# State-space stage: a carried recurrence, a logistic weight and an earlier list of live states

### Which function is being tuned?

```python
def _selective_scan(u, delta, A, Bm, Cm, Dv):
    dA = jnp.einsum('bld,dn->bldn', delta, A)
    dB_u = jnp.einsum('bld,bld,bln->bldn', delta, u, Bm)
    shifted = jnp.concatenate([dA[:, 1:], jnp.zeros_like(dA[:, :1])], axis=1)
    e = jnp.exp(jnp.flip(jnp.cumsum(jnp.flip(shifted, axis=1), axis=1), axis=1))
    x = jnp.cumsum(dB_u * e, axis=1) / (e + 1e-12)
    y = jnp.einsum('bldn,bln->bld', x, Cm)
    return y + u * Dv
...
xc = jax.nn.swish(causal_conv(x_int) + conv_b)      # x_int, res: halves of x @ W_in
dl, Bm, Cm = jnp.split(xc @ W_x, [DT_RANK, DT_RANK + N_STATE], axis=-1)
delta = jax.nn.softplus(dl @ W_dt + b_dt)
A = -jnp.exp(A_log)
y = _selective_scan(xc, delta, A, Bm, Cm, D_param) * jax.nn.swish(res)
return y @ W_out
```

### Which lines change?

A state is now computed with the recurrence x[l] = x[l-1] e[l] + (u delta B)[l], in which e = exp(A delta) of the token, by one scan whose multiplier is e; e is zero at each sequence's first token. The factor e_sum / (e_sum + 1e-12) becomes sigmoid(A S - ln 1e-12), which is multiplied by C. The product of u delta and B moves from GpSimd to VectorE, where it takes the place of the product with e; GpSimd keeps one product of a state. The small correction of the softplus' logarithm moves from GpSimd to VectorE, in another form. The list of live states is made from the last token's delta, ahead of the scans for S, which come between its steps and behind it. Two chunks are in work in place of three, the double buffers of S, Y and the list go, and u has two in place of three. The run-time loop has one level for the first four states and two more for others, in place of three levels.

```diff
-        STEPS = range(-3, CHUNKS + 1)
+        STEPS = range(-2, CHUNKS + 1)
 
         def live_states(eng, ch, body):
 
-            row = todo_i[:, ch % 2]
+            row = todo_i[:]
             eng.wait_ge(s["todo_ready"], ch + 1)
             count = eng.value_load(row[0:1, NS:NS + 1], min_val=0, max_val=NS)
             done = eng.value_load(row[0:1, NS + 1:NS + 2], min_val=0, max_val=NS * CHUNKS)
-            with eng.Fori(0, NS // GROUP ** 2) as far:
-                with eng.If(far * GROUP ** 2 < count):
-                    with eng.Fori(0, GROUP) as mid:
-                        with eng.If((far * GROUP + mid) * GROUP < count):
-                            with eng.Fori(0, GROUP) as near:
-                                k = (far * GROUP + mid) * GROUP + near
-                                with eng.If(k < count):
-                                    body(row, k, done)
+            with eng.Fori(0, GROUP) as near:
+                with eng.If(near < count):
+                    body(row, near, done)
+            with eng.If(count > GROUP):
+                with eng.Fori(1, NS // GROUP) as mid:
+                    with eng.If(mid * GROUP < count):
+                        with eng.Fori(0, GROUP) as near:
+                            k = mid * GROUP + near
+                            with eng.If(k < count):
+                                body(row, k, done)
...
             def products(ch):
                 def one(row, k, done):
-                    state = pool.value_load(row[0:1, bass.ds(k, 1)], min_val=0, max_val=NS - 1)
-
-                    kit.hold(pool, s["e_ready"], done + k + 1)
-                    pool.tensor_copy(acol[:], A[:, bass.ds(state, 1)]).then_inc(s["acol_ready"], 1)
-                    kit.hold(pool, s["b_in"], (done + k + 1) * 16)
-                    pool.tensor_tensor(Bb[:], u[:, ch % 3], Bb[:], ALU.mult).then_inc(s["t_ready"], 1)
                     kit.hold(pool, s["c_in"], (done + k + 1) * 16)
-                    kit.hold(pool, s["r_ready"], done + k + 1)
-                    pool.tensor_tensor(r[:], r[:], Cb[:], ALU.mult).then_inc(s["rc_ready"], 1)
-                    kit.hold(pool, s["rc_ready"], done + k + 1)
+                    kit.hold(pool, s["w_ready"], done + k + 1)
+
+                    kit.hold(pool, s["t_ready"], done + k + 1)
+                    kit.hold(pool, s["wc_free"], done + k + 1)
+                    pool.tensor_tensor(wc[:], w[:], Cb[:], ALU.mult).then_inc(s["wc_ready"], 1)
+                    kit.hold(pool, s["wc_ready"], done + k + 1)
                     pool.sem_inc(s["c_free"], 1)
 
-                need(pool, "du_ready", ch + 1)
                 live_states(pool, ch, one)
                 pool.sem_inc(s["todo_read"], 1)
 
-            def residue(n):
-
-                for p in range(PIECES):
-                    need(pool, "ey_ready", n * PIECES + p + 1)
-                    pool.tensor_scalar(rest[:], ey[:, two(p)], 1.0, -1.0, ALU.add, ALU.add)
-                    pool.drain()
-                    pool.tensor_tensor(rest[:], ey[:, two(p)], rest[:], ALU.subtract)
-                    pool.drain()
-                    need(pool, "lw_ready", n * PIECES + p + 1)
-                    pool.tensor_tensor(lw[:, two(p)], lw[:, two(p)], rest[:], ALU.add).then_inc(s["rest_ready"], 1)
-                    pool.drain()
-
             for ch in STEPS:
-                if there(ch + 3):
-                    roots(ch + 3)
+                if there(ch + 2):
+                    roots(ch + 2)
                 if there(ch):
                     products(ch)
-                if there(ch + 2):
-                    residue(ch + 2)
 
         @block.scalar
         def _(act):
@@ -1525,18 +1508,23 @@
             act.wait_ge(s["consts"], 2)
             act.activation(A[:], A[:], ACT.Exp).then_inc(s["consts"], 1)
 
+            def logs(n):
+                for p in range(PIECES):
+                    need(act, "ey_read", n * PIECES + p + 1)
+                    act.activation(lw[:, two(p)], lw[:, two(p)], ACT.Ln).then_inc(s["lw_ready"], 1)
+
             def skip_term(n):
 
+                need(act, "yg_ready", n * PIECES)
+                need(act, "u_out", (n + 1) * PIECES)
+                act.activation(Y[:], u[:, n % 2], ACT.Copy, scale=chan[:, 6:7]).then_inc(s["y_ready"], 1)
+
+            def convolved(n):
+
                 need(act, "yg_ready", (n - 1) * PIECES)
-                need(act, "u_out", (n + 1) * PIECES)
-                act.activation(Y[:, n % 2], u[:, n % 3], ACT.Copy, scale=chan[:, 6:7]).then_inc(s["y_ready"], 1)
-
-            def convolved(n):
-
-                need(act, "yg_ready", (n - 2) * PIECES)
                 for p in range(PIECES):
                     need(act, "conv_done", n * PIECES + p + 1)
-                    act.activation(u[:, n % 3, two(p)], ps_c[p][:], ACT.Silu, bias=chan[:, 4:5]).then_inc(s["u_out"], 1)
+                    act.activation(u[:, n % 2, two(p)], ps_c[p][:], ACT.Silu, bias=chan[:, 4:5]).then_inc(s["u_out"], 1)
 
             def gates(n):
                 for p in range(PIECES):
@@ -1566,16 +1554,14 @@
 
             def powers(ch):
                 def one(row, k, done):
-                    kit.hold(act, s["acol_ready"], done + k + 1)
+                    state = act.value_load(row[0:1, bass.ds(k, 1)], min_val=0, max_val=NS - 1)
 
                     kit.hold(act, s["e_free"], done + k + 1)
-                    act.activation(e[:], S[:, ch % 2], ACT.Exp, scale=acol[:]).then_inc(s["e_ready"], 1)
-                    act.drain()
-
-                    kit.hold(act, s["r_free"], done + k + 1)
-                    act.activation(r[:], e[:], ACT.Ln, bias=tiny[:])
-                    act.drain()
-                    act.activation(r[:], r[:], ACT.Exp, scale=-1.0).then_inc(s["r_ready"], 1)
+                    act.activation(e[:, :, 1:LEN], delta[:, :, 1:LEN], ACT.Exp, scale=A[:, bass.ds(state, 1)]).then_inc(s["e_ready"], 1)
+
+                    need(act, "delta_free", ch + 1)
+                    kit.hold(act, s["c_free"], done + k + 1)
+                    act.activation(w[:], S[:], ACT.Sigmoid, scale=A[:, bass.ds(state, 1)], bias=guard[:]).then_inc(s["w_ready"], 1)
 
                 live_states(act, ch, one)
                 act.sem_inc(s["todo_read"], 1)
@@ -1588,48 +1574,47 @@
                     act.activation(xt[:, n % 3, q, :, 3:LEN + 3], ps_t[:], ACT.Copy).then_inc(s["xt_out"], 1)
 
             def sizes(n):
+
+                act.drain()
                 for p in range(PIECES):
                     need(act, "dt_done", n * PIECES + p + 1)
-                    need(act, "rest_ready", (n - 1) * PIECES + p + 1)
                     need(act, "delta_free", n)
                     act.activation(ey[:, two(p)], ps_z[p % 2][:], ACT.Abs, bias=chan[:, 5:6])
                     act.activation(delta[:, two(p)], ps_z[p % 2][:], ACT.Relu, bias=chan[:, 5:6]).then_inc(s["z_out"], 1)
                     act.drain()
-                    act.activation(ey[:, two(p)], ey[:, two(p)], ACT.Exp, scale=-1.0).then_inc(s["ey_ready"], 1)
-                act.drain()
-                for p in range(PIECES):
-                    act.activation(lw[:, two(p)], ey[:, two(p)], ACT.Ln, bias=1.0).then_inc(s["lw_ready"], 1)
+                    act.activation(ey[:, two(p)], ey[:, two(p)], ACT.Exp, scale=-1.0)
+                    act.drain()
+                    act.activation(lw[:, two(p)], ey[:, two(p)], ACT.Identity, bias=1.0).then_inc(s["ey_ready"], 1)
 
             for ch in STEPS:
+                if there(ch):
+                    logs(ch)
+                    skip_term(ch)
                 if there(ch + 1):
-                    skip_term(ch + 1)
-                if there(ch + 2):
-                    convolved(ch + 2)
+                    convolved(ch + 1)
                 if there(ch):
                     gates(ch)
-                if there(ch + 2):
-                    mixes(ch + 2)
+                if there(ch + 1):
+                    mixes(ch + 1)
                 if there(ch):
                     powers(ch)
-                if there(ch + 3):
-                    tokens(ch + 3)
                 if there(ch + 2):
-                    sizes(ch + 2)
+                    tokens(ch + 2)
+                if there(ch + 1):
+                    sizes(ch + 1)
...
 
-            def sums(n):
+            def sizes(n):
+                for p in range(PIECES):
+                    need(dve, "ey_ready", n * PIECES + p + 1)
+                    dve.scalar_tensor_tensor(ey[:, two(p)], lw[:, two(p)], -1.0, ey[:, two(p)], ALU.add, ALU.subtract).then_inc(s["ey_read"], 1)
+                dve.drain()
+                for p in range(PIECES):
+                    dve.tensor_tensor(delta[:, two(p)], delta[:, two(p)], ey[:, two(p)], ALU.subtract)
+                if there(n - 1):
+                    add(n - 1)
+                dve.drain()
+                for p in range(PIECES):
```

(157 more changed lines are left out.)

### What did one profiled run look like?

How to read it: one execution, slowest core, us unless ns; L and a number is a source line. 1 busy time by engine, 2 the same in 40 slices (tenths; PEclk the granted TensorE clock), 3 DMA queues, 4 the chain that set the end, 5 groups by cost and what they waited for, 6 DMA issues and landing times. The chain is left out here.

```text
span 3826.5 us, 67415 instructions
## 1 busy us (share of the span) xinstructions
PE 2544.0 (66%) x17436; PEld 1645.3 (43%) x17436; DVE 2059.1 (54%) x4833; ACT 1304.6 (34%) x2512; POOL 1787.9 (47%) x1767
## 2 busy tenths in 40 slices
PE   2555559996888886999999963444313433189980
PEld 1333338886666662333333321222112323088880
DVE  2222223332788884666666647788775887211114
ACT  0111113322566662444444444555532111022220
POOL 6777730000333332333333225665551677577772
PEclk9777779998899998999999986666655555565565
DMA  1111110000100003000000001111210000154444
GB/s 28 24 25 24 25 22 11 11 12 19 31 12 0 0 1 127 0 0 0 0 0 0 0 15 75 68 66 57 87 55 24 22 26 25 42 133 125 129 120 133
DMA packets 195656, 150.69 MB, mean 39 GB/s; under 512 B 123383, under 2 KB 167701, under 8 KB 190451
## 3 DMA queue, kind: packets, MB, share of 16 engines
q1 hardware_dynamic: 118364, 91.32, 8.1%
q0 software_dynamic: 30720, 29.62, 3.3%
q10 hardware_dynamic: 46487, 28.82, 2.6%
HBM read 105.09 MB, written 46.73 MB: 40 GB/s over the span
## 5 line engine op out<-in xcount | busy, mean ns | idle before, releaser
L168 POOL DMA_INDIRECT gath<-in_emb,rows_now x384 | 396.3, 1032 | 128.5 <-issue 128.5
L2279 POOL DMA_INDIRECT ys_dram<-y,to x320 | 314.6, 983 | 128.9 <-issue 84.2
L1015 POOL TENSOR_TENSOR hid<-up,wide 126x512 f32<-126x512 f32 (+1 forms) x96 | 121.4, 1265 | 476.5 <-PE ps_d L1288 451.6
L1191 ACT ACTIVATE gate<-ps_g 128x512 f32<-128x512 f32 (+2 forms) x352 | 210.0, 597 | 373.4 <-PE ps_u L1260 284.1
L1945 POOL DMA_INDIRECT xs_dram<-rows,slot_now x256 | 265.5, 1037 | 114.5 <-issue 113.3
L1260 PE MATMUL ps_u<-xw,w 64*128 64x512 f32 x512 | 279.7, 637 | 0.0
L1259 PE MATMUL ps_g<-flt,w 64*128 64x512 f32 x512 | 279.4, 636 | 0.1
L1124 DVE TENSOR_TENSOR hid<-ps_u,gate 128x512 f32<-128x512 f32 x256 | 173.3, 687 | 161.0 <-ACT gate L1191 131.7
L2260 DVE CAST to<-x 128x4 uint32<-128x4 f32 x80 | 14.7, 184 | 327.8 <-DMA ys_dram<-y,to 324.8
L406 POOL COPY yt<-YT 128x128 f32 x64 | 18.5, 289 | 367.3 <-PE ps_vg L480 328.4
L293 PE MATMUL ps_t<-ident,ys 128*128 128x128 f32 x64 | 17.4, 428 | 234.2 <-DVE ys L244 234.2
(11 more groups left out here) (399 smaller groups left out, 7481.0 us busy)
## 6 DMA issues: line engine op xcount, KB each, us to landing
Bb<-bc_dram SPq DMA_DIRECT2D x16, 1024.0 KB, 4.7
Cb<-bc_dram SPq DMA_DIRECT2D x16, 1024.0 KB, 6.5
w<-in_moe_w ACTq DMA_DIRECT2D x160, 96.0 KB
w<-in_moe_w SPq DMA_DIRECT2D x160, 96.0 KB
xs_dram<-pad SPq DMA_DIRECT2D x8, 1320.0 KB, 15.2
x<-xs_dram SPq DMA_DIRECT2D x80, 132.0 KB, 2.5
bc_dram<-bc ACTq DMA_DIRECT2D x32, 256.0 KB, 2.0
got<-ys_dram SPq DMA_DIRECT2D x16, 512.0 KB, 5.2
```

Of the source, the lines that this page charges most:

```text
L168: pool.indirect_dma_start(gath[:, b, n, t, :], None, a[f"emb{n + 2}"], bass.IndirectOffsetOnAxis(ap=rows_now[:, b, n, t:t + 1], axis=0), b ...
L1015: pool.tensor_tensor(hid[r, j], up[r, j], wide_s[r, j], ALU.mult).then_inc(s["hid_p"], 1)
L1191: act.activation(gate[r, j % 4], ps_g[r, (j + b) % 2], ACT.Silu).then_inc(s["gated"], 1)
L2279: pool.indirect_dma_start(ys.rearrange("p t d -> (p t) d"), bass.IndirectOffsetOnAxis(ap=to[:, b, t:t + 1], axis=0), y[:, b, t, :], None, ...
```

### What were the times without the change?

| | |
|---|---|
| time, median of 3 | 3831.87 us |
| profiled execution, own time | 3828.29 us |
| its span | 3826.5 us |
| TensorE busy / mean granted clock | 2544.0 us (66%) / 0.775 |
| VectorE busy | 2059.1 us (54%) |
| ScalarE busy | 1304.6 us (34%) |
| GpSimd busy | 1787.9 us (47%) |
| in 2228 to 2950 us, VectorE, ScalarE, GpSimd, TensorE | 521.26, 350.13, 373.98, 269.32 us |
| live states, all 8 chunks | 16 |

### What was expected?

The prediction took stages in series to bound the kernel, with VectorE busiest in the state-space stage. From 3832 us it took 43 (6 us a chunk over seven) and 47 (earlier first product), giving 3742 us, range 3700 to 3785.

### What happened to the run time?

New time over old: 0.9703, so faster.

The changed kernel takes 3714.48 us (median of four runs, 3712.31 to 3719.66) where the kernel before took 3830.27 us in the same comparison. The ratio is 0.9703, with a 95% interval of 0.9689 to 0.9717: faster by 3.0%, or 116 us. The forecast was 3742 us, a gain of 90 us.

The account below looks back on a forecast made before the run.

Parts of the forecast that it names:

- VectorE bounds the stage and time off it is time off the kernel: State-space stage: VectorE is the busiest engine, and shortening this stage, in series with others, shortens the kernel one for one.
- One wide GpSimd product a state instead of two takes 8 us a chunk off VectorE: State loop, two live states a chunk: one GpSimd product fewer each takes away 2 x 4.1 = 8 us; scans near 8.9 us.
- The softplus correction off GpSimd is worth 4 us a chunk: State-space stage: with the softplus correction off GpSimd, VectorE is disturbed about 4 us less.
- The shorter loop gives back 2.6 us a chunk, 18 us over the seven chunks of the sum: Loop over live states: the shorter loop gives back about half of the 5.19 us before the gated product.
- Eight new 512-wide operations a chunk on VectorE cost 5.5 us: State-space stage: VectorE gains eight 512-wide operations a chunk, costing about 5.5 us.
- A wait of 3 us a chunk for the list of live states: VectorE waits some 3 us for the list, its transpose now standing behind the next chunk's mixing products.
- ScalarE's table loads stay hidden: ScalarE in the state-space stage: its table loads add no time to the kernel.
- The feared case: Shallower pipeline: ScalarE's work stands end to end with VectorE's preparation, chunks cost 88 us, kernel 3860 us; slower 0.04.
- The first product comes 47 us earlier, by the shallower pipeline: Start of the state-space stage: one chunk of preparation instead of two precedes the first state product, putting it 47 us earlier.

### Why the gain came out larger than forecast

The kernel took 3714.5 us, 116 us less than before, where 90 us less was forecast. The main cause is that VectorE and GpSimd shut each other out in these operations, and GpSimd now has less to do: it is busy for 164 us of the state-space stage, after 373. This is about 61 us of the gain. With the product of u delta and B alone moved to VectorE the kernel took 3799.6 us, 28 us less, although VectorE had 37 us more to do; with the softplus correction alone left out on GpSimd it took 3794.7 us, 33 us less. The second cause is the shorter run-time loop over the live states: with the three-level loop put back the changed kernel took 3751.2 us, 37 us more. The two edits on GpSimd's work and the loop, together in the kernel before, gave 3722.3 us, 106 us less, with the pipeline of three chunks, the logarithm and exponential and the old order of list and scans still in place.

One term of this is not a gain by itself. Leaving the correction out saved 33 us, but the changed kernel still makes it, on VectorE, for about 37 us net. What pays for that is the recurrence, which takes one wide product a state off VectorE (16 x 2.29 = 37 us). Both figures are reckoned from the rows; neither part was run by itself.

Point by point, as the prediction had it:

- **VectorE bounds the stage and time off it is time off the kernel**: right. Its busy time fell by 107.5 us, its idle time stayed (197 and 199 us), and the stage went from 708.3 to 597.1 us. But busy time alone does not tell it: with GpSimd's product let go earlier VectorE was busy for 56 us more in a stage of the same length, since the same delay shows as idle time or as a longer operation.
- **One wide GpSimd product a state instead of two takes 8 us a chunk off VectorE**: right in size. Moved alone, the product of u delta and B saved 28 us net of 37 us of new work, so some 65 us of delay went, which is 8 us a chunk. The operation that pays was wrong: I expected scans of 8.9 us; they stayed at 4.42, and GpSimd's product ran behind the scan, so that VectorE waits 4.45 us ahead of the next product. The sum is the same.
- **The softplus correction off GpSimd is worth 4 us a chunk**: right, 33 us over eight chunks with it left out.
- **The shorter loop gives back 2.6 us a chunk, 18 us over the seven chunks of the sum**: too small; 37 us measured, over eight. I took half of the 5.19 us of idle time ahead of the gated product away by judgement; 3.7 us of it went, 30 us in all, and 3 us more lie ahead of the states' first products, which I had not counted. This is the largest term that was mis-sized.
- **Eight new 512-wide operations a chunk on VectorE cost 5.5 us**: 4.6 by the rows (40.2 us of new work less 3.6 on u, over eight chunks). I left out that u becomes one wide product.
- **A wait of 3 us a chunk for the list of live states**: there, 28.7 us in all, 3.7 to 5.5 us each time. With all scans for S put ahead of the making of the list that wait was nearly gone and the kernel took the same time (3721.0 us, within the noise), since waits for the square roots and for B grew in its place; it was not a loss of its own.
- **ScalarE's table loads stay hidden**: right. VectorE's only wait for ScalarE within the stage's work is 19.1 us for the softplus sizes, all in chunk 0, and the stretch of ScalarE ahead of them holds one load, of 1.28 us. The feared case, ScalarE's chain end to end with VectorE's at 88 us a chunk, did not come: chunks took 68.1 us.
- **The first product comes 47 us earlier, by the shallower pipeline**: the size was right by luck (47.7 us from the stage's start), the reason only in part. With the pipeline of three chunks kept and GpSimd's work and the loop cut down it came 19.9 us earlier, so at most 27.8 us are the pipeline's; and 18.2 us of that came back as longer chunks. The step that failed is the one that counts the early start as a gain beside the chunks: by the program's order, preparation that is no longer done ahead is done later, between the states. That this is all of the 18.2 us is not shown: part of it may be the wait for the transposed candidates, 15.2 us over the first four chunks, which the deeper pipeline did not have. The shallower pipeline and what else parts the two kernels (the recurrence, the correction on VectorE, the list) are worth 8 us together, not 47, and even these 8 us are not clear of the noise (ratios 0.9719 and 0.9703, with intervals that overlap).

The gain missed by 26 us. From the first product to the stage's end 63.5 us were saved (574.4 to 511.0) and 43 forecast, and of those 20 us the loop is 19 (37 measured, 18 in the sum). Another 2.8 us lie ahead of the stage, where the kernels do the same work. The sum held as well as it did because GpSimd's disturbance, which the forecast took off the chunks alone, fell in the preparation of the first chunks too.

Left open: neither the recurrence with its sigmoid nor the depth of the pipeline was undone by itself, so the worth of each is only reckoned. The recurrence also takes one pass over the wide tile and one table load a state off ScalarE (29.0 and 20.5 us over the 16 states, by the rows of before and after); no run shows what that is worth.

### What carries over to other kernels?

Where VectorE is the busiest engine, a GpSimd operation with inputs in SBUF is no free helper: compare its length with what VectorE would need for the same work, here 4.5 against 2.29 us, and count it on VectorE's line. Look for it in the spread of one shape's durations (2291 ns least, 6559 most, for the sum into Y before), for the trace books it as busy; where the program itself makes VectorE wait for GpSimd it shows as idle time (71.2 us here). Count the passes of a run-time loop that do nothing. Count an earlier start as a gain only after the work that was done ahead has been put back into the later chunks.

### What did the runs show of the hardware?

- A scan is shut out as a product is. Its length was 4.42 us alone and 8.39 us when GpSimd's product was ahead of it; when it was ahead, GpSimd's product took 8.70 us in place of 4.50. In both cases the one that came second ended about one undisturbed length after the first was done (4.3 us in each). The Trainium skill, page "SBUF — State Buffer", section "Who interferes with whom", says that a VectorE instruction with two SBUF inputs contends with a GpSimd instruction that reads SBUF, and that the order of issue decides who blocks; the traces agree, with the numbers above, and add the scan to it.
- Because of this it did not matter when GpSimd's product was let go: 3716.1 us without its wait for VectorE's first product, 3714.5 us with it.
- Small operations are caught too: an 8-element product (lastbc, of two inputs in SBUF) took 3.82 us once in the kernel before, beside GpSimd's wide product, in place of 0.15. It ended with that product, at 2359.5 us.
- Leaving three nested run-time loops of four passes each after two states left VectorE idle for 5.2 to 6.5 us; leaving one loop of four passes and a skipped branch, 1.5 to 2.1 us.
